# Taking the units of a wide cross-attention in pairs on TensorE

### What is the reference?

```python
def _L1_xattn_ref(x, context, Wq, Wk, Wv, Wo, bo):
    NUM_HEADS, HEAD_DIM = 8, 64
    q = (x @ Wq).reshape(B, N, NUM_HEADS, HEAD_DIM).transpose(0, 2, 1, 3)
    k = (context @ Wk).reshape(B, M, NUM_HEADS, HEAD_DIM).transpose(0, 2, 1, 3)
    v = (context @ Wv).reshape(B, M, NUM_HEADS, HEAD_DIM).transpose(0, 2, 1, 3)
    attn = jax.nn.softmax(jnp.einsum('bhnd,bhmd->bhnm', q, k) * HEAD_DIM ** (-0.5), axis=-1)
    out = jnp.einsum('bhnm,bhmd->bhnd', attn, v)
    return out.transpose(0, 2, 1, 3).reshape(B, N, INNER) @ Wo + bo
x = x + _L1_xattn_ref(_layernorm(x, axis=-1), ctx_1024, ...)   # x (2, 512, 256), ctx_1024 (2, 1024, 256)
```

### What does the change do?

TensorE's loop takes two units at a time. The four half-scores of both units come first, with the side products of both units spread over the four places behind them; then follow the values of the two units before, back to back, with nothing between or behind them. The order of the side products among themselves, and the programs of the other engines, are as they were.

```diff
-                for u in range(units + LAG):
-                    due = len(side_tasks(u // CT, u % CT)) if u < units else 0
-                    for piece in range(3):
-                        if piece < 2 and u < units:
-                            scores(u, piece)
-                        if piece == 2 and u >= LAG:
-                            pv(u - LAG)
-                        for _ in range((due + piece) // 3):
+                for u in range(0, units + LAG, 2):
+                    due = sum(len(side_tasks(w // CT, w % CT)) for w in (u, u + 1) if w < units)
+                    for piece in range(4):
+                        if u < units:
+                            scores(u + piece // 2, piece % 2)
+                        for _ in range(due * (piece + 1) // 4 - due * piece // 4):
                             side(n)
                             n += 1
+                    if u >= LAG:
+                        pv(u - LAG)
+                        pv(u - LAG + 1)
                 for n in range(n, len(order)):
                     side(n)
```

### Where does the old version spend its time?

One profiled execution on the slowest core, in us unless ns is written; L12 is line 12 of the kernel. 1 busy time (PEld: TensorE's weight loads), 2 busy tenths in 40 slices (PEclk: granted clock), 3 DMA queues, 4 the chain that ended last, 5 costly groups with the idle time before them and its releaser, 6 DMA issues. The chain is left out here.

```text
span 1475.4 us, 21396 instructions
## 1 busy us (share of the span) xinstructions
PE 1182.9 (80%) x7228; PEld 769.2 (52%) x7228; DVE 939.0 (64%) x1751; ACT 717.6 (49%) x990; POOL 448.0 (30%) x386
## 2 busy tenths in 40 slices
PE   5467776889999959788838498479999996199995
PEld 4400014722233249788827376355555543189995
DVE  6657775599998345576657585366787663465664
ACT  3299992516665823343413154335555442454541
POOL 2320000361121225211444334216555464530014
PEclk9765558859999979999968699679999998599998
DMA  4341701441210013433240530100000000552324
GB/s 131 106 105 37 173 0 35 162 97 33 66 33 1 1 53 95 133 109 87 83 140 19 154 88 2 58 0 1 1 1 1 1 1 9 163 162 87 108 91 147
DMA packets 94793, 102.21 MB, mean 69 GB/s; under 512 B 16097, under 2 KB 84594, under 8 KB 93922
## 3 DMA queue, kind: packets, MB, share of 16 engines
q1 hardware_dynamic: 85762, 81.93, 19.9%
q0 software_dynamic: 4752, 13.09, 2.6%
q10 hardware_dynamic: 4176, 5.82, 1.4%
HBM read 72.47 MB, written 28.21 MB: 68 GB/s over the span
## 5 line engine op out<-in xcount | busy, mean ns | idle before, releaser
L763 ACT ACTIVATE xaa_probs<-xaa_sc 128x1024 f32<-128x1024 f32 x128 | 125.7, 1021 | 86.0 <-PE xaa_sc L707 85.9
L825 DVE TENSOR_REDUCE xaa_mx<-xaa_side 128x1 f32<-128x512 f32 x256 | 158.3, 681 | 12.5 <-PE xaa_side L685 12.0
L1051 POOL TENSOR_TENSOR c_total<-c_total,c_probs 128x1024 f32<-128x1024 f32 x48 | 117.3, 2444 | 73.4 <-ACT c_probs L1180 72.1
L840 DVE SCALAR_TENSOR_TENSOR yaa_probs<-yaa_sc,yaa_lnb 128x1024 f32<-128x1024 f32 x64 | 78.1, 1224 | 55.0 <-ACT yaa_lnb L773 55.0
L685 PE MATMUL xaa_side<-xa_kst,xa_qst 96*128 96x512 bf16 x256 | 106.5, 420 | 6.9 <-DVE xaa_mx L825 4.4
L1180 ACT ACTIVATE c_probs<-c_sc 128x1024 f32<-128x1024 f32 x64 | 65.6, 1024 | 95.0 <-PE c_sc L1109 94.6
L707 PE MATMUL yaa_sc<-ya_qst,ya_kst 96*128 96x512 bf16 x128 | 59.3, 565 | 50.6 <-DVE yaa_probs L840 38.0
L1214 DVE TENSOR_REDUCE c_mx<-c_side 128x1 f32<-128x512 f32 x128 | 83.7, 687 | 22.1 <-PE c_side L1077 22.0
L707 PE MATMUL xaa_sc<-xa_qst,xa_kst 98*128 98x512 bf16 x256 | 94.9, 388 | 1.6 <-ACT xaa_probs L763 1.3
L773 ACT ACTIVATE yaa_lnb<-yaa_lnb,yat_peak 128x1024 f32<-128x1024 f32 x64 | 73.5, 1149 | 2.1
L707 PEld LDWEIGHTS yaa_sc<-ya_qst,ya_kst 96*128 96x128 bf16 x128 | 8.5, 108 | 121.8 <-DVE yaa_probs L840 90.3
(11 more groups left out here) (568 smaller groups left out, 3665.5 us busy)
## 6 DMA issues: line engine op xcount, KB each, us to landing
g_raw<-in_L_ffn_W SPq DMA_DIRECT2D x64, 256.0 KB, 3.4
f_raw<-in_L_ffn_w_gate SPq DMA_DIRECT2D x32, 128.0 KB, 2.3
f_raw<-in_L_ffn_w_up SPq DMA_DIRECT2D x32, 128.0 KB, 2.4
f_raw<-in_L_ffn_w_down SPq DMA_DIRECT2D x32, 128.0 KB, 2.4
xa_k_parts<-xap_kc SPq DMA_DIRECT2D x4, 768.0 KB, 3.7
xn<-f_sorted ACTq DMA_DIRECT2D x23, 130.0 KB, 2.1
f_sorted<-blank SPq DMA_DIRECT2D x1, 2944.0 KB, 12.4
g_rows<-g_sorted POOLq DMA_DIRECT2D x22, 130.0 KB, 2.4
```

Of the source, the lines that this page charges most:

```text
L763: nc.scalar.activation(probs[:, u % PR, 0:cols], sc[u % NS][:, 0:cols], ACT.Exp, scale=float(D) ** -0.5).then_inc(probs_ready, 1)
L825: ins = nc.vector.tensor_reduce(out=out[:, i // 2 % 4, i // 8, i % 2:i % 2 + 1], in_=ps[:, :], op=ALU.max, axis=AX.X)
L840: nc.vector.scalar_tensor_tensor(out=probs[:, u % PR, :], in0=sc[u % NS][:, :], scalar=3.0 + YAT_EPS, in1=lnb[:, u % 3, :], op0=ALU.add, o ...
L1051: nc.gpsimd.tensor_tensor(out, probs[:, (u - 1) % PR, :] if kt == 1 else out, probs[:, u % PR, :], ALU.add).then_inc(summed, 1)
```

### How fast was the old version?

| what | before |
|---|---|
| time, median of 3 | 1478.69 us |
| profiled execution | 1477.16 us, span 1475.4 us |
| PE / DVE / ACT / POOL busy, whole span | 80% / 64% / 49% / 30% |
| scores of the stage, first to last | 992.8 to 1224.8 us |
| value matmuls L1122 | 256 records, 68.6 us, 616 ns mean |
| exponentials L1180 | 64, 65.6 us, 1024 ns mean |
| row maxima L1214 on VectorE | 128, 83.7 us, 687 ns mean |
| running sums L1051 on GpSimd | 48 of one form, 117.3 us, 2444 ns mean |

### Did it help?

The edit hardly moved the run time (-0.45%).

The changed kernel takes 1472.83 us (median of 7 runs, 1472.19 to 1476.56) against 1478.85 us of the kernel before (7 runs): a ratio of 0.9955, 95% interval 0.9942 to 0.9968, or some 6 us less. The profiled execution of after took 1472.37 us with a span of 1470.5 us; that of before had a span of 1475.4 us, 4.9 us more. The likeliest time had been put at 1470 us, in a range that holds the result.

What follows compares the result with a forecast made beforehand. TensorE was taken to bound the stage; 28 pairs at 0.36 us gave 10 us, less 1 to 2 us for the row-maxima products, net some 8.5 us, so 1470 us was predicted, range 1465 to 1476.

Steps and rivals of the forecast that it cites:

- the size per pair: In TensorE's order, a pair of value products pays entry and exit once instead of twice, saving 0.36 us.
- the products of the row maxima: On TensorE, now alone between scores, they cost up to 0.36 us for each of seven, 1 to 2 us.
- the feared wait: A pair's second exponential waits for the first value product: 1.02 us in 28 pairs, 28.6 us if open; held unlikely.
- Seven pairs of heads: 28 of 32 pairs of value products gain 10 us; the four in the last pair of heads count nothing.
- little wait for VectorE: VectorE rises from 77% to about 81% busy, each maximum at 0.69 us with three buffers, with little wait expected.
- The sum: Over the stage, 10 us from 28 pairs against 1 to 2 us for row maxima: net some 8.5 us.

### Why was the prediction right, and which step of it missed?

The stage takes eight pairs of heads in turn, each in eight units of 128 keys. For a unit TensorE makes full matmuls (the scores) and a value product of 64 columns; the change puts the value products of two units back to back.

**The main cause.** TensorE sets the pace of the stage, and a value product costs it 1.22 us alone between full matmuls, but 0.855 us when another one stands ahead of it. Pairing pays that entry and exit, 0.36 us, once for two units. A pair of heads fell from 30.50 to 29.37 us, and after six of them the stage was 7.95 us ahead; 5.09 us of this was left at its end. With the value products taken apart again and all else as in the change, the kernel took 1479.62 us, a ratio of 0.9995 to the kernel before, and a pair of heads 30.38 us. With only the pairing, and the side products (those for other pairs of heads) where they had been, the ratio was 0.9958, beside 0.9955 for the whole change, and a pair of heads took 29.90 us; this kernel won less per pair of heads but did not wait at the border of the last two. The Trainium skill, on the page "TensorEngine Tiling (Array Packing)", under Key Properties, says that changing the tiling mode drains TensorE. The trace agrees: behind a value product that stands alone the next full matmul starts 1.01 us after it, and the weight load in between shows the same 0.81 us gap whichever engine the profile names as its releaser.

**Right: the size per pair.** It had been put at 0.36 us for each two units, less 1 to 2 us in all for the products of the row maxima, which lose the value product that stood beside them. Four times 0.36 is 1.44 us for a pair of heads. From the last full matmul ahead to the second one behind, less two full matmuls at 0.23 us, the row-maxima products and the value product beside them took 2.62 us before (1103.47 to 1106.55); standing alone these products took 1.60 us (1100.06 to 1102.12), and with a lone value product of 1.22 us that is 2.82. The loss is 0.20 us, 1.4 us for seven, so 1.24 us was to be expected for a pair of heads, and 1.13 us came in the steady ones.

**Right: the feared wait stays covered.** The exponential of a pair's second unit does wait for the first value product: ScalarE's waits for value products are 42.5 us, in 17 places. But no score matmul waited for it, since the second value product and the next two half-scores lie between. The 28.6 us that this could have cost did not appear.

**Missed: VectorE and the seventh pair of heads.** Seven pairs of heads had been counted as gaining, with little wait for VectorE, whose busy share was to rise from 77 to 81%. In a steady pair of heads it fell to 76% (22.20 of 29.37 us), as a division pass that had taken 2.77 us beside one of GpSimd's sums now took 0.69. But an average over the stage said nothing of its fullest place. In the seventh pair of heads GpSimd adds without a gap for 13.29 us, two passes of the division take 2.75 and 2.73 us beside it, and VectorE is late with the negated maxima that the last pair of heads needs. From the copy of the accumulator to that negation it took 17.22 us before and 17.91 us after. The row maxima themselves were done sooner after that copy (10.12 us, before 10.47), but the maximum over their 128x8 results took 1.57 us beside GpSimd's sums and not 0.53. TensorE's wait for the negation grew from 1.65 to 2.74 us, and this pair of heads lost 1.86 us where a gain had been counted (from one copy of the accumulator to the next 24.90 us, before 23.04).

**Missed: the wait costs more than its length.** The sum had no term for the clock. After the 2.74 us the granted clock fell to 0.50, the lower level, and the first running sum of the last pair of heads came 5.85 us behind its first score matmul, before 4.46. Of the 7.95 us, 2.07 us were lost there (about 0.69 on VectorE and 1.39 on the clock; in the order of the changed kernel with the clock at 1.00, as it came out with one division put later, that distance was 4.37 us). In the last pair of heads GpSimd's sums, from first to last, took 18.22 us and before 18.72, but the denominators' product behind them took 1.97 us at a clock of 0.50 and not 1.08: up to the last division 0.39 us more was lost, and 0.40 us in the output. With the division of the sixth pair of heads put behind the negation, the wait was gone, the clock stayed at 1.00 there, the last division came 4.69 us sooner than in the changed kernel, and the kernel took 1467.41 us, a ratio of 0.9908.

**What was luck.** The sum had a net gain of 8.5 us over seven pairs of heads, which is 7.3 us over six; six gave 7.95, and then 2.86 us went again by steps that the sum did not have. The stage kept 5.09 us, and the time fell by 6.0; the 0.9 us between these two is well within the spread of the kernel before (1477.43 to 1483.73 us). That the time still came within 3 us of 1470 is owed to the sizes of these losses, which nothing in the sum had bounded.

### What carries over to other kernels?

Where TensorE goes back and forth between full matmuls and narrow-column ones, read from the trace what a lone narrow product costs and what one more behind it adds; the difference is what each grouping gives, and the buffers between the stages say how far one can group. Then look where another engine is full in one place only: a gain on the bound engine ends there, and the trace shows it as one wait in one pair of heads, not as a share. A wait attributed to an engine right behind such a product may be the product's own exit: see whether it has the same length where another engine, or none, is named.

### What did the runs show of the hardware?

- A pause of TensorE of 2.74 us, at a granted clock of 1.00 until then, was followed by 3.1 us at 0.50 (1201.40 to 1204.50 us), in which score matmuls started 0.43 us apart; a pause of 1.65 us at the same place in the kernel before was not. There the longer wait cost 1.4 us above its length. The length of the pause alone does not tell: in the kernel before, a pause of 3.55 us at the stage's end was followed by a product of 1.08 us at 1.00, and the clock was at 0.50 only behind the next pause, of 4.38 us; in the changed kernel a pause of 4.37 us at that end was followed by 0.50 within the product behind it. What else decides stays open.
- The same pass of VectorE over 128x512, with two operands from SBUF, took 0.69 us in the steady pairs of heads of the changed kernel and 2.75 us where GpSimd was adding at the time (from 1188.56 to 1201.85 us without a gap). In the kernel before it took 2.77 us in a steady pair of heads as well (1041.19 to 1043.96 us), beside a running sum from 1040.64 to 1043.41 us. The Trainium skill, on the page "SBUF — State Buffer", under SBUF: two separate sides, calls the port pair of these two engines an exclusive lock held for a whole instruction. The rows agree, as the pass started while the addition ran and ended 0.55 us behind its end, a little less than the 0.69 us that it takes alone. The change moved the steady pairs of heads out of this collision. Their gain does not come from this: with the value products taken apart again the pass took 2.75 us, yet TensorE's weight loads waited only 0.6 us for row maxima in the whole stage, and a pair of heads still took 30.38 us.
